# Expert weights in three blocks of 6 KB a partition, with separate transfers for the two layers

## The diff under test

A pair's 18 KB of a partition is cut in three parts of 6 KB, and in DRAM each part of all 128 partitions lies together. The first-layer part (two blocks) and the second-layer part (one block) are loaded by two transfers, with a set of eight semaphores each. TensorE waits for the first before `hidden_layer` and for the second before `output_layer`. From the ninth pair on, the first-layer part is issued when the hidden layer eight pairs earlier is done, and the second-layer part, as before, after the output layer eight pairs earlier.

```diff
+THIRD = WPAIR // 3
...
-        w_in = [stack.enter_context(nc.semaphore(f"w_in{n}")) for n in range(SLOTS)]
+        w_in = [[stack.enter_context(nc.semaphore(f"{name}_in{n}")) for n in range(SLOTS)] for name in ("w13", "w2")]
...
+def load_hidden(sp, w_slot, wexp, w_in, k):
+    to = w_slot[k % SLOTS][:, 0:W13].rearrange("p (a n) -> p a n", a=2)
+    sp.dma_start(to, wexp[k, 0:2].rearrange("a p n -> p a n")).then_inc(w_in[0][k % SLOTS], 16)
+
+
+def load_output(sp, w_slot, wexp, w_in, k):
+    sp.dma_start(w_slot[k % SLOTS][:, W13:WPAIR], wexp[k, 2]).then_inc(w_in[1][k % SLOTS], 16)
...
         def weights(n):
-            sp.dma_start(w_slot[n][:, :], wexp[n]).then_inc(w_in[n], 16)
+            load_hidden(sp, w_slot, wexp, w_in, n)
+            load_output(sp, w_slot, wexp, w_in, n)
...
+            sp.wait_ge(hidden, 1)
+            load_hidden(sp, w_slot, wexp, w_in, SLOTS)
             for k in range(SLOTS, PAIRS):
+                if k + 1 < PAIRS:
+                    sp.wait_ge(hidden, k - SLOTS + 2)
+                    load_hidden(sp, w_slot, wexp, w_in, k + 1)
                 sp.wait_ge(y_full, k - SLOTS + 1)
-                sp.dma_start(w_slot[k % SLOTS][:, :], wexp[k]).then_inc(w_in[k % SLOTS], 16)
+                load_output(sp, w_slot, wexp, w_in, k)
...
             def hidden_layer(k):
-                pe.wait_ge(w_in[k % SLOTS], 16 * (k // SLOTS + 1))
+                pe.wait_ge(w_in[0][k % SLOTS], 16 * (k // SLOTS + 1))
...
             def output_layer(k):
                 pe.wait_ge(gT_in, k + 1)
+                pe.wait_ge(w_in[1][k % SLOTS], 16 * (k // SLOTS + 1))
...
     wexp = np.concatenate([w13.reshape(PAIRS, P, W13), w2a.reshape(PAIRS, P, W2A), w2b.reshape(PAIRS, P, W2B)], axis=2)
+    wexp = wexp.reshape(PAIRS, P, 3, THIRD).transpose(0, 2, 1, 3)
```

## The program it belongs to

```python
logits = x @ router_w.T
wts, idx = jax.lax.top_k(jax.nn.softmax(logits, axis=-1), 8)      # 64 experts
wts = wts / jnp.sum(wts, axis=-1, keepdims=True)
...
pos = jnp.arange(R) - starts[e_s]                                 # place in the expert's list
valid = pos < 64                                                  # capacity
xg = zeros((64, 64, 512)).at[e_s, pos_c].add(where(valid, x[tok_s], 0))
h = silu(einsum('ecd,efd->ecf', xg, w1)) * einsum('ecd,efd->ecf', xg, v1)   # 192 hidden
y = einsum('ecf,efd->ecd', h, w2)
yr = y[e_s, pos_c] * where(valid, w_s, 0)[:, None]
return zeros((T, 512)).at[tok_s].add(yr)
```

## Baseline

| | |
|---|---|
| time, median of 3 runs | 1886.22 us (1878.35 to 1887.61) |
| profiled execution: time / span | 1883.48 / 1881.7 us |
| TensorE busy | 1725.4 us (92%) |
| VectorE / ScalarE / GpSimd busy | 70% / 44% / 37% |
| DMA moved | 145.46 MB, mean 77 GB/s |
| weight transfers | 32 of 2304 KB, median 11.7 us from issue to landing |
| DMA engines' busy share, last seven slices of 47 us | 2, 6, 9, 9, 9, 8, 3 tenths |

### One profiled run, no edit

How to read it: one execution, slowest core, us unless ns; L and a number is a source line. 1 busy time by engine, 2 the same in 40 slices (tenths; PEclk the granted TensorE clock), 3 DMA queues, 4 the chain that set the end, 5 groups by cost and what they waited for, 6 DMA issues and landing times. The chain is left out here.

```text
span 1881.7 us, 29740 instructions
## 1 busy us (share of the span) xinstructions
PE 1725.4 (92%) x8898; PEld 909.1 (48%) x8898; DVE 1320.9 (70%) x3721; ACT 828.8 (44%) x2962; POOL 705.2 (37%) x903
## 2 busy tenths in 40 slices
PE   6799999999999999999999999999999785688886
PEld 2355555554545555555555555555555443222222
DVE  3576777787878787878787877778787745644443
ACT  0464545454545454545454545555554611121221
POOL 2344443434343434343444444443343310232332
PEclk9899999999999999999999999999999897799898
DMA  5000000000001010101010101010104052699983
GB/s 198 23 1 12 34 25 34 24 33 24 34 23 39 18 44 13 46 11 46 11 46 11 46 11 46 11 46 0 46 0 189 10 235 87 211 369 355 356 279 45
DMA packets 36515, 145.46 MB, mean 77 GB/s; under 512 B 3120, under 2 KB 3376, under 8 KB 32112
## 3 DMA queue, kind: packets, MB, share of 16 engines
q1 hardware_dynamic: 29296, 127.01, 17.5%
q0 software_dynamic: 7168, 17.83, 4.4%
HBM read 118.08 MB, written 26.76 MB: 77 GB/s over the span
## 5 line engine op out<-in xcount | busy, mean ns | idle before, releaser
L408 POOL TENSOR_SCALAR ex<-ex,rden 128x128 f32<-128x128 f32 (+1 forms) x512 | 403.6, 804 | 536.8 <-DVE cmul L683 536.8
L466 ACT ACTIVATE ex<-psum,low 128x128 f32<-128x128 f32 (+1 forms) x1024 | 417.0, 422 | 405.9 <-DVE low L674 405.7
L928 PE MATMUL psum<-wqkv_sb,xnT 128*128 128x512 f32 x768 | 357.9, 610 | 6.4 <-DVE rope L665 5.6
L674 DVE TENSOR_REDUCE low<-psum 128x2 f32<-128x256 f32 (+1 forms) x512 | 259.2, 547 | 60.3 <-PE psum L958 60.3
L928 PE MATMUL psum<-wo_sb,oT 128*128 128x512 f32 x512 | 226.7, 596 | 3.6 <-DVE oT L819 3.4
L928 PEld LDWEIGHTS psum<-wqkv_sb,xnT 128*128 128x128 f32 x768 | 141.1, 193 | 162.2 <-issue 162.2
L692 DVE SCALAR_TENSOR_TENSOR diff<-ex,cmul 128x128 f32<-128x128 f32 (+1 forms) x512 | 189.2, 430 | 42.7 <-POOL ex L408 42.6
L466 ACT ACTIVATION_READ_ACCUMULATOR ex<-psum,low 128x1 f32 x1024 | 211.4, 206 | 0.0
L387 POOL TENSOR_SCALAR ve<-mv 128x1 f32<-128x1 f32 x96 | 21.8, 227 | 377.0 <-DVE mv L639 376.8
L474 ACT COPY diffT<-psum 128x384 f32<-128x384 f32 x256 | 111.2, 494 | 91.4 <-PE psum L938 90.7
L928 PEld LDWEIGHTS psum<-wo_sb,oT 128*128 128x128 f32 x512 | 95.5, 191 | 113.2 <-issue 109.0
(11 more groups left out here) (170 smaller groups left out, 2446.6 us busy)
## 6 DMA issues: line engine op xcount, KB each, us to landing
w_slot<-wexp SPq DMA_DIRECT2D x32, 2304.0 KB, 11.7
table<-row SPq DMA_DIRECT2D x16, 576.0 KB, 2.8
xt<-x SPq DMA_DIRECT2D x16, 512.0 KB, 3.2
ct<-ctx SPq DMA_DIRECT2D x16, 512.0 KB, 3.2
x<-x SPq DMA_DIRECT2D x16, 512.0 KB, 3.2
out<-x SPq DMA_DIRECT2D x16, 512.0 KB, 2.7
wqkv_sb<-wqkv SPq DMA_DIRECT2D x3, 1024.0 KB, 8.3
wo_sb<-wo SPq DMA_DIRECT2D x1, 2048.0 KB, 14.6
```

Source lines behind the costliest of these rows:

```text
L408: ins = nc.gpsimd.tensor_scalar(ex[:, j % 2, 2 * h, s], ex[:, j % 2, 2 * h, s], rden[:, j % 2, k:k + 1], None, ALU.mult)
L466: ins = nc.scalar.activation(ex[:, j % 2, q, s], psum[:, q, s], ACT.Exp, bias=low[:, j % 2, k:k + 1], scale=-1.0, accum_out=den[:, j % 2, ...
L674: ins = vec.tensor_reduce(low[:, j % 2, at:at + 2], psum[:, 2 * h:2 * h + 2, t * P:P + 2 * t * P], AX.X, ALU.min)
L928: return nc.tensor.matmul(out_, lhsT, rhs, start=start, stop=stop)
```

## On the chip

Run time went down by 1.6%.

| | before | after |
|---|---|---|
| time, median | 1885.17 us (1878.35 to 1887.61, 4 runs) | 1853.32 us (1850.53 to 1854.67, 4 runs) |
| span of the profiled execution | 1881.7 us | 1850.8 us |
| ratio after to before | | 0.984, 95% interval 0.9825 to 0.9856 |
| scatter-add, issue to landing, 1660 to 1800 us: least / median / most | 5.1 / 9.8 / 18.6 us | 8.6 / 9.6 / 11.1 us |
| weight transfers, median from issue to landing | 11.7 us | 15.2 us (first layer), 17.2 us (second) |

The account below looks back on a forecast made before the run. The prediction held the 32 expert pairs bound by scatter-adds landing slowly behind 18 KB weight packets, not by weight arrival. Of a 35 us ceiling it took 25: 1883 - 25 = 1858 us, range 1845 to 1882.

Parts of the forecast that it names:

- The landing of a scatter: Expert stage: 16 scatter packets alternating with weight packets take 14.4 us at 18 KB, 6.6 us at 6 KB; landing about 10 us.
- the price: Expert stage, 1643 to 1820 us: about 3.2 us saved per two pairs, times 11, a ceiling of 35 us.
- What the slow scatter cost: Expert stage: two pairs take about 16.7 us, against 13.5 us once weights are in; eleven times, 35 us.
- The discount: Expert stage: only 25 of the 35 us taken as gain, as the scatter still meets full queues.
- The weights: Expert stage: weights fall behind by at most 1.5 us a pair, 35 us over 24 loads, covered by eight 6.7 us slots.
- the separate semaphores and the earlier issue: Expert-stage weight loads: semaphores by themselves remove nothing, no weight wait being on the chain; earlier first-layer issue adds a little.
- The way to the other side: Weight loads: 0.09 us per 6 KB packet adds 2.1 us a pair, 51 us in all; about 1905 us; slower given 0.09.

## Afterwards

### Why the prediction was right

**The cause.** The faster time comes from the smaller weight packets: a scatter-add's packets no longer queue behind rows of 18 KB. The change took the kernel from 1885.17 to 1853.32 us. With 6 KB pieces alone, by one transfer on one semaphore at the old issue point, it took 1853.88 us, against 1883.09 us for the kernel before measured beside it. The same pieces cut out of the old DRAM layout gave 1853.58 us.

**The landing of a scatter.** The prediction set 16 scatter packets an engine for two pairs against as many weight packets: 14.4 us with 18 KB rows, 6.6 us with 6 KB, and so landings of about 10 us. Measured: at most 18.6 us and 11.1 us. The sum leaves out some 3 to 4.5 us of these slowest landings. With blocks of 9 KB the same sum gives 8.6 us, and the chain of that kernel showed 11.8 to 12.6 us. So the slope with the packet's size is right to about a microsecond.

That the two queues alternate one to one is borne out by their packets. Where both had work, the traces count as many of one queue as of the other, small packets included (packets, MB, share). First the kernel before, 1700 to 1708 us:

```profile
q1 hardware_dynamic: 170, 2.84, 83.1%
q0 software_dynamic: 171, 0.53, 19.5%
```

The changed kernel, 1702 to 1706 us:

```profile
q1 hardware_dynamic: 173, 1.00, 62.8%
q0 software_dynamic: 172, 0.32, 43.1%
```

What the sum lacks is a start. Beside weight packets of 6, 9 or 18 KB alike, the first packet of a couple moves about 4.8 us after its first scatter is issued, 2.9 us after its second; with the loads left out it is 2.2 us after the first. From the last packet to the landing it is another 0.5 to 1.1 us. Why the start takes longer beside the loads stays open.

The prediction also took every couple's scatters to meet weight packets. Before the change only about every other couple did, as the slow landings held up the loads themselves; the price was not harmed, since it was taken from the mean pace of two couples.

**What the slow scatter cost.** The prediction priced it as one lump, 16.7 us for two pairs against 13.5 us, times eleven: 35 us. By the issue times of the scatter-adds, the first eleven intervals were 179.56 us before and 148.47 us after, 16.3 and 13.5 us each, or 31.1 us. The lump has two parts. TensorE's wait at the output layer for ScalarE, which waited for the landing, fell from 20.5 to 0.5 us in the waits from 1590 us on. And at four places of the chain, after a slow landing, TensorE ran on at a lower clock. The chain of the kernel before shows the output layer and the next hidden layer after such a wait (start us, us, what):

```profile
1743.80 1.98 PE psum L1459 x4
1745.77 1.90 PE psum L1463 x4
1747.68 3.75 PE psum L1442 x16
```

The same work in the changed kernel:

```profile
1740.10 1.08 PE psum L1476 x4
1741.18 1.01 PE psum L1480 x4
1742.18 2.75 PE psum L1458 x16
```

That is 7.63 against 4.84 us. Summed over the four such places in the chain the excess is 2.46 + 2.79 + 1.60 + 2.75 = 9.6 us; with the 20.0 us of waits, 29.6 of the 31 us. The split is rough, as one of the six waits, 1.89 us at 1677.43 us, lies off the chain.

**The discount.** The prediction took 25 us of its 35, because the scatter would still meet full DMA queues. This step was mis-sized in both terms: the ceiling was 31 us, not 35, and no discount was due. The second scatter of a couple is issued 1.9 us after the first, so with a landing of at most 11.1 us a couple has landed some 13 us after its first issue, before the next is ready at 13.44 us. The kernel without any loads in this stage is no faster (1855.44 us). The two errors, a ceiling 4 us too high and a discount of 10 us too much, partly cancel; that 1858 us came within 5 us of the measured time is in part luck. The mechanism is not.

**The weights.** They were to fall behind by up to 35 us, covered by the eight slots. The median landing rose to about 22 us in this stretch, at most 33.1 us, and TensorE waited for none of them. That the separate semaphores and the earlier issue add little holds too: the difference to the pieces alone (1853.88 us) is 0.6 us, less than the spread of either kernel's runs.

**The way to the other side**, 0.09 us of fixed cost for each 6 KB packet and 1905 us, did not come about: the weights' queue took 39.5 us of engine time a MB with 18 KB and with 6 KB packets. The fixed share had been read off gather and scatter packets, and it does not carry over to plain loads. The price of 2.1 us a pair was also too high by its own rule, as it charged all 24 packets of 6 KB that an engine moves for a pair, and nothing to the 8 rows of 18 KB that they replace.

### What to carry to other kernels

When a short transfer on the critical path shares the DMA engines with bulk loads, look at the packet size of the bulk: here a contiguous row of up to 18 KB was one packet, and the short transfer paid for one at each of its own. Cutting the rows moves no fewer bytes and fills the engines as before; it changes who waits, which pays when the bulk has slack (here eight slots) and the short transfer has none. Stop cutting when the landing fits in the compute time it has to hide behind: a landing of 12 us still cost 10 us of time here, one of 10 to 11 us none. And look past the median: here it was the same before and after, and the slow half of the landings set the time.

### What the hardware showed that was not expected

TensorE can pay twice for a wait. In the kernel before it did 0.67 us of work between 1739.00 and 1743.80 us, waiting 4.13 us for the result behind the scatter, and came back at a granted clock of 0.50, the lower of its two levels, 1.2 GHz (us, busy us with instruction counts of PE, PEld, DVE, ACT, POOL, then PEclk, DMA share, GB/s):

```profile
1739.00:1743.80 4.80, 0.67 (x7) 0.43 (x5) 0.28 (x1) 1.23 (x4) 1.01 (x1) 0.90 1.01 428
1743.80:1747.68 3.88, 3.88 (x10) 0.66 (x12) 2.68 (x7) 0.43 (x1) 3.22 (x3) 0.50 0.92 189
```

In the kernel with 9 KB blocks the longest such wait was 1.7 us, and the clock stayed at 1.00 from 1640 to 1840 us. The length of the wait alone does not decide it: in the kernel before, a wait of 2.74 us that ended at 1662.12 us left the clock at 1.00, and one of 1.89 us that ended at 1677.43 us was followed by 0.50:

```profile
1662.10:1667.00 4.90, 4.88 (x25) 1.59 (x26) 2.70 (x7) 1.05 (x3) 3.99 (x4) 1.00 1.01 315
1678.00:1681.40 3.40, 3.40 (x10) 0.59 (x8) 2.14 (x6) 0.50 (x1) 2.63 (x3) 0.50 0.97 339
```

SyncE also slows in issuing: an issue of a weight transfer takes 0.34 to 0.37 us as a rule, but up to 6.77 us in the changed kernel after 1734 us, where six to eight earlier transfers were outstanding. In the kernel before, with at most one outstanding, the longest in this stage was 0.35 us. That the backlog slows the issue is read from the two coming together and was not tested. TensorE waited for no weights in either kernel, so it cost nothing.
